# Layer norm of three attentions applied by ScalarE, with a per-token scale and shift

**Profile.** How to read it: one execution, slowest core, us unless ns; L and a number is a source line. 1 busy time by engine, 2 the same in 40 slices (tenths; PEclk the granted TensorE clock), 3 DMA queues, 4 the chain that set the end, 5 groups by cost and what they waited for, 6 DMA issues and landing times.

```text
span 2177.5 us, 43127 instructions
## 1 busy us (share of the span) xinstructions
PE 1791.1 (82%) x14929; PEld 1359.4 (62%) x14929; DVE 1431.4 (66%) x3912; ACT 826.8 (38%) x1388; POOL 426.1 (20%) x530
## 2 busy tenths in 40 slices
PE   6997788879999979971881677768984999999998
PEld 3665355567888856661660434434663988888888
DVE  5775677767767658871333767777877766666764
ACT  2553234423333336630440322215651444444443
POOL 3321233300000023325005134433320000000000
PEclk9998799989999989975995978889996999999999
DMA  2030000000000000410212100000000000000000
GB/s 95 12 131 2 1 2 1 2 1 1 0 0 0 0 15 16 164 58 36 63 39 60 53 1 1 0 10 16 17 2 1 1 1 0 0 0 0 0 0 40
DMA packets 24623, 45.77 MB, mean 21 GB/s; under 512 B 2080, under 2 KB 17056, under 8 KB 23200
## 3 DMA queue, kind: packets, MB, share of 16 engines
q1 hardware_dynamic: 22432, 39.64, 5.2%
q0 software_dynamic: 2048, 4.20, 0.6%
HBM read 34.53 MB, written 9.31 MB: 20 GB/s over the span
## 4 chain that ended last, share of the span: by engine, by line
PE 53%; DVE 20%; issue 10%; DVEq 7%; ACT 4%; POOL 3%; POOLq 1%; DMA 1%; ACTq 0%; SPq 0%
PE psum L120 5%; PE psum L1932 4%; PE psum L122 4%; PE psum L121 4%; PE psum L1180 4%; PE psum L223 3%; PE psum L211 3%; PE psum L199 3%; PE psum L1921 3%; PE psum L193 2%; PE psum L250 2%; DVE psum L435 2%; DVEq L434 2%; DVE work L2013 2%; PE psum L1404 2%
## 5 line engine op out<-in xcount | busy, mean ns | idle before, releaser
L603 POOL TENSOR_TENSOR rstd<-veps,minus_half 128x4 f32<-128x4 f32 x70 | 70.9, 1012 | 1039.9 <-DVE veps L596 735.1
L1972 ACT ACTIVATE work<-psum 128x384 f32<-128x384 f32 (+1 forms) x192 | 102.8, 536 | 274.1 <-PE psum L122 267.2
L433 DVE TENSOR_REDUCE top<-psum 128x16 f32<-128x1024 f32 x128 | 156.1, 1220 | 53.6 <-PE psum L199 52.9
L1932 PE MATMUL psum<-arena_a,work 128*128 128x128 f32 x1408 | 189.2, 276 | 0.0
L366 ACT ACTIVATE work<-psum 128x1024 f32<-128x1024 f32 x128 | 131.4, 1026 | 147.8 <-DVE psum L435 147.0
L557 POOL TENSOR_SCALAR work<-work,const,zero 128x512 f32<-128x512 f32 x240 | 187.3, 801 | 0.0
L2013 DVE TENSOR_TENSOR work<-psum,work 128x384 f32<-128x384 f32 (+1 forms) x192 | 117.6, 612 | 99.8 <-PE psum L122 83.7
L359 ACT ACTIVATE work<-psum 128x512 f32<-128x512 f32 x256 | 138.8, 595 | 113.0 <-PE psum L211 112.7
L1932 PEld LDWEIGHTS psum<-arena_a,work 128*128 128x128 f32 x1408 | 172.9, 192 | 0.2 <-ACT work L1980 0.2
L120 PE MATMUL psum<-f_high,hx_high 128*128 128x448 f32 (+2 forms) x384 | 156.0, 406 | 20.4 <-DVEq L114 20.4
L435 DVE TENSOR_TENSOR psum<-psum,top 128x1024 f32<-128x1024 f32 x128 | 157.8, 1233 | 9.5
(11 more groups left out here) (303 smaller groups left out, 3538.9 us busy)
## 6 DMA issues: line engine op xcount, KB each, us to landing
work<-ctx_t_dram SPq DMA_DIRECT2D x32, 256.0 KB, 2.9
arena_b<-f_w_dram SPq DMA_DIRECT2D x2, 2048.0 KB, 11.6
arena_a<-f_w_dram SPq DMA_DIRECT2D x2, 2016.0 KB, 20.1
arena_a<-f_w_dram SPq DMA_DIRECT2D x2, 1536.0 KB, 10.2
work<-f_b_dram SPq DMA_DIRECT2D x1, 2560.0 KB, 10.7
X<-x_dram SPq DMA_DIRECT2D x1, 2048.0 KB, 12.5
work<-ctx_n_dram SPq DMA_DIRECT2D x8, 256.0 KB, 3.5
out_dram<-X SPq DMA_DIRECT2D x1, 2048.0 KB, 6.3
```

Of the source, the lines that this page charges most:

```text
L1932: last = pe.matmul(k.bank[6][:, 0:P], k.hid3T[n % 2][:, f * P:(f + 1) * P], self.chunks[n][1][:, f, :], start=(n == 0 and f == 0), stop=(n ...
```

**Timings so far.**

| | before |
|---|---|
| time, median of 3 | 2181.46 us |
| profiled execution | 2179.53 us, span 2177.5 us |
| mean granted TensorE clock | 0.917 of full speed |
| TensorE matmul busy | 1791.1 us (82%) |
| VectorE busy | 1431.4 us (66%) |
| ScalarE busy | 826.8 us (38%) |
| GpSimd busy | 426.1 us (20%) |
| x0, 19 to 198 us | PE 172.2, DVE 124.9, ACT 94.6, POOL 56.9 us busy of 179 |
| f0, 198 to 440 us | PE 194.8, DVE 163.9, ACT 86.1, POOL 73.4 us busy of 242 |
| x1, most of it, 770 to 930 us | PE 141.5, DVE 116.9, ACT 88.0, POOL 55.7 us busy of 160 |
| x3, most of it, 1490 to 1625 us | PE 126.8, DVE 106.0, ACT 86.0, POOL 45.2 us busy of 135 |
| norm on VectorE, L420, for x0, x1, x3 | 108 of 128 x 128, mean 349 ns |
| exponential on ScalarE, L366 | 128 of 128 x 1024, mean 1026 ns |
| keeping transposed probabilities on ScalarE, L359 | 256 of 128 x 512, mean 595 ns |

**Task.**

```python
def _layernorm(x, axis=-1, eps=1e-05):
    m = jnp.mean(x, axis=axis, keepdims=True)
    v = jnp.var(x, axis=axis, keepdims=True)
    return (x - m) / jnp.sqrt(v + eps)

# an attention of the kind that is touched (x1); x0 adds a decay to the scores, x3 has no window
q = Q @ Wq + bq ; k = K @ Wk + bk ; v = V @ Wv + bv      # Q = _layernorm(x), K = V = context
scores = jnp.einsum('bhqd,bhkd->bhqk', q, k) / jnp.sqrt(jnp.float32(D_K))
probs = jax.nn.softmax(scores, axis=-1)
out = jnp.einsum('bhqk,bhkd->bhqd', probs, v)
x = x + jnp.tanh(g) * (out @ Wo + bo)
```

**Patch.** In x0, x1 and x3 the norm (x - mean) * rstd is written as x * rstd + (-mean * rstd). VectorE also negates the mean in its statistics, GpSimd multiplies that by rstd after the power, and ScalarE applies scale and shift with four activations per group: for group 0 as its first work, for group 1 at the end of its prologue, for group g+2 ahead of the fourth tile of group g. VectorE's statistics of the next group wait until ScalarE has used the ones before. In f0 the norm stays on VectorE. In all four attentions statistics, power and norm of the group behind the last tokens are left out.

```diff
--- before.py
+++ after.py
@@ -159,8 +159,7 @@
 
         self.nq = nq = 2 if self.rope else 1
         self.s, self.past = k.signals(
-            {n: GROUPS + 1 for n in ("stats", "rstd", "xn")}
-            | {n: GROUPS for n in ("lnT", "hT", "aTp", "aT", "wo", "X")}
+            {n: GROUPS for n in ("stats", "rstd", "xn", "lnT", "hT", "aTp", "aT", "wo", "X")}
             | {n: nq * GROUPS for n in ("q", "QT", "k", "KT")} | {n: GROUPS for n in ("v", "V")}
             | {"kblk": 2 * GROUPS}
             | {n: TILES for n in ("scores", "shifted", "exp", "pv", "attn")} | {n: 2 * TILES for n in ("pT", "PT")}
@@ -351,6 +350,15 @@
                                           src[up * S:(up + 1) * S], ACT.Copy)
                 last.then_inc(s["V"], 1)
 
+        def normalise(n):
+            act.wait_ge(s["rstd"], past["rstd"] + n + 1)
+            if n >= 1:
+                act.wait_ge(s["lnT"], past["lnT"] + n)
+            for c in range(TPG):
+                last = act.activation(k.xn[:, c, :], k.X[:, n * TPG + c, :], ACT.Identity, bias=k.rms[:, c:c + 1],
+                                      scale=k.rstd[:, c:c + 1])
+            last.then_inc(s["xn"], 1)
+
         def turned(t, c):
             for half in range(2):
                 act.wait_ge(s["pT"], past["pT"] + 2 * t + 1 + half)
@@ -381,15 +389,21 @@
                 evacuate(what, g + 1, 1 - gp)
 
         def prologue():
+            if not self.rope:
+                normalise(0)
             for what in ("lnT",) if self.rope else ("k", "lnT", "q"):
                 evacuate(what, 0, 0)
             exp(0, 0)
             evacuate("v", 0, 0)
             exp(1, 1)
+            if not self.rope:
+                normalise(1)
 
         def body(g, gp, first, last):
             for c in range(TPG):
                 t = g * TPG + c
+                if c == 3 and g + 2 < GROUPS and not self.rope:
+                    normalise(g + 2)
                 place(c, "A", g, gp, first, last)
                 turned(t, c)
                 place(c, "B", g, gp, first, last)
@@ -408,21 +422,23 @@
         misc = k.bank[7]
 
         def stats(n):
-            layer_stats(dve, k, n, s["stats"])
+            if not self.rope and n >= 1:
+                dve.wait_ge(s["xn"], past["xn"] + n)
+            layer_stats(dve, k, n, s["stats"], not self.rope)
 
         def normalise(n):
+            if not self.rope:
+                return
             dve.wait_ge(s["rstd"], past["rstd"] + n + 1)
             if not (isinstance(n, int) and n < 1):
                 dve.wait_ge(s["lnT"], past["lnT"] + n)
             for c in range(TPG):
                 x = k.X[:, bass.ds(n * TPG + c, 1), :]
-                dst = k.XH[:, bass.ds(n * TPG + c, 1), :] if self.rope else k.xn[:, c, :]
-                last = dve.tensor_scalar(dst, x, k.mv[:, c, 0:1], k.rstd[:, c:c + 1], ALU.subtract, ALU.mult)
-            if self.rope:
-                dve.drain()
-                for c in range(TPG):
-                    last = dve.tensor_scalar(k.xn[:, c, :], k.XH[:, bass.ds(n * TPG + c, 1), :],
-                                             k.rms[:, c:c + 1], 0.0, ALU.mult, ALU.add)
+                dve.tensor_scalar(k.XH[:, bass.ds(n * TPG + c, 1), :], x, k.mv[:, c, 0:1], k.rstd[:, c:c + 1], ALU.subtract, ALU.mult)
+            dve.drain()
+            for c in range(TPG):
+                last = dve.tensor_scalar(k.xn[:, c, :], k.XH[:, bass.ds(n * TPG + c, 1), :],
+                                         k.rms[:, c:c + 1], 0.0, ALU.mult, ALU.add)
             last.then_inc(s["xn"], 1)
 
         def shift(t, c):
@@ -531,9 +547,9 @@
                 place(c, "C", g, gp, last)
                 if c == 3 and not first:
                     residual(g - 1)
-                if c == 1 and not last:
+                if c == 1 and g + 2 < GROUPS:
                     stats(g + 2)
-                if c == 2 and not last:
+                if c == 2 and g + 2 < GROUPS:
                     normalise(g + 2)
 
         def tail():
@@ -559,14 +575,15 @@
             last.then_inc(s["kblk"], 2 if len(heads) == HB else 1)
 
         def prologue():
-            layer_rstd(pool, k, 0, s, past, self.rope)
+            layer_rstd(pool, k, 0, s, past, self.rope, not self.rope)
             block_keys(0, 0, range(HB // 2))
-            layer_rstd(pool, k, 1, s, past, self.rope)
+            layer_rstd(pool, k, 1, s, past, self.rope, not self.rope)
 
         def body(g, gp, first, last):
             if not last:
                 block_keys(g + 1, 1 - gp, range(HB))
-                layer_rstd(pool, k, g + 2, s, past, self.rope)
+            if g + 2 < GROUPS:
+                layer_rstd(pool, k, g + 2, s, past, self.rope, not self.rope)
 
         run_unrolled(prologue, body, lambda: None)
 
@@ -585,7 +602,7 @@
             load(g, g % 2)
 
 
-def layer_stats(dve, k, n, done):
+def layer_stats(dve, k, n, done, shift=False):
 
     for c in range(TPG):
         dve.bn_stats(k.bn[:, c, :], k.X[:, bass.ds(n * TPG + c, 1), :].rearrange("p a n -> p (a n)"))
@@ -593,14 +610,19 @@
     for c in range(TPG):
         dve.bn_aggr(k.mv[:, c, :], k.bn[:, c, :])
     dve.drain()
+    if shift:
+        dve.tensor_scalar(k.rms[:, :], k.mv[:, :, 0], -1.0, None, ALU.mult)
     dve.tensor_scalar(k.veps[:, :], k.mv[:, :, 1], EPS, None, ALU.add).then_inc(done, 1)
 
 
-def layer_rstd(pool, k, n, s, past, rms=False):
+def layer_rstd(pool, k, n, s, past, rms=False, shift=False):
 
 
     pool.wait_ge(s["stats"], past["stats"] + n + 1)
     last = pool.tensor_tensor(k.rstd[:, :], k.veps[:, :], k.minus_half[:, 0:TPG], ALU.pow)
+    if shift:
+        pool.drain()
+        last = pool.tensor_tensor(k.rms[:, :], k.rms[:, :], k.rstd[:, :], ALU.mult)
     if rms:
         pool.drain()
         pool.tensor_tensor(k.rms[:, :], k.mv[:, :, 1], k.rstd[:, :], ALU.mult)
```

**Estimate beforehand.** TensorE was taken to bound x0, VectorE's chain x1 and x3. Gains of 8.4 us in steady groups and 1.4 at the tails, less 3.3 in prologues, made 6.5 us off: 2174.5 us predicted, range 2164 to 2181.

**Effect.** Change in run time: +0.67%.

The changed kernel takes 2196.45 us, median of 6 runs (2194.40 to 2200.09); the kernel before took 2181.81 us in the 6 runs beside them. The ratio is 1.0067, 95% interval 1.0055 to 1.0080: 14.6 us slower, where 2174.5 us and a gain were forecast.

A forecast was written before the change was run, and what follows sets the result against it.

The forecast's parts named there:

- What bounds the attentions: x0, x1, x3: TensorE almost gapless in x0, so no gain there; VectorE the chain in x1 and x3, about 18.5 us a group.
- The gain per group: Steady groups of x1 and x3: 1.10 us off VectorE, TensorE bounds after about 0.7 us per group; 8.4 us in all.
- The tail: Behind the last tokens of x1 and x3: dropped statistics and norm give perhaps 0.7 us more in each.
- The cost of ScalarE's norm: Four 128-column activations per group at 0.28 us each, 1.1 us in all, into 0.8 to 1 us of idle time.
- The prologues: Start of x0, x1, x3: group 1's keys about 3 us later; 0.4 us plus 0.7 for group 0, 3.3 us lost in all.
- f0, the rotary attention: Rotary attention: TensorE and latencies rule there, so nothing was counted for the dropped statistics and norm.

**Why the prediction was wrong.**

**The main cause was not in the forecast at all: VectorE's loop in the last part lost its place in the instruction stream.** The change took 163 instructions out of VectorE's program ahead of the last part, a mixture of experts whose code it does not touch. The forecast had no term for it: it added up only the attentions. That part's loop of 318 instructions, which had gone round without fetching an instruction, then fetched about five packets of 8 KB in every turn, and VectorE stood at each of five jumps back, 2.79 us in the one that was followed; the tile at the jump took 2.6 to 3.8 us longer each time, 16.1 us in all. TensorE, which needs VectorE's product for its next transposes, waited 2.46 us behind that one, and its mean granted clock over 20 us from there was 0.91 where it had been 1.00. The part took 557.7 us and not 539.8. With 35 idle instructions put back on VectorE, to restore the loop's place modulo 128 instructions, and nothing else altered, the changed kernel took 2180.0 us and not 2196.45, and the part 539.8 us. With 93 idle instructions in the kernel before, norm still on VectorE, the part took 555.4 us and the kernel 2194.5. So the loop cost 16.4 us, more than the whole net loss of 14.6, and the rest of the change comes out about even (ratio 0.9992, 0.9983 to 1.0002), where a gain of 6.5 us was forecast. The steps below say where that went.

The Trainium skill has the mechanism: "Runtime: NRT & Kernel Launch", Instruction fetch mechanics, says that prefetch is purely sequential and that a taken branch to a target outside the current window waits for a transfer of it. The trace agrees as to the stall and where it sits. The page speaks of 16 KiB blocks of 256 instructions; the packets on VectorE's queue here are 8 KB, by which 128 instructions go to a packet, and the measurement decides for this queue. That only the place modulo one packet matters was the working rule: the loop was fast when it began at instruction 3696 or 3568 of the compiled program and slow at 3533 or 3789, where the two slow places are two packets apart. The runs bear the rule out but do not prove it, and what makes one place fit and the other not stays open.

**What bounds the attentions: right.** The forecast said that TensorE bounds x0, so that nothing is won there in its steady groups, and that VectorE's chain bounds x1 and x3. In x0 the offset to the kernel before stays at 4.9 us from tile 3 to tile 31: nothing won. In x1 and x3 the wait of 0.56 us ahead of the key projection vanished.

**The gain per group: right in kind, slightly too large.** 0.7 us for six groups in each of two attentions, 8.4 us, was forecast; 0.65 and 0.61 us were measured, 7.6 us. The scores' wait of 0.26 us for the blocked keys stayed.

**The tail: about right.** 0.7 us was forecast in each of x1 and x3 for the dropped empty group; with that alone done, the profile shows 0.5 us in each, too little for the times to settle (2182.58 against 2181.97 us).

**The cost of ScalarE's norm: undersized.** Four activations were put at 1.1 us, scaled from activations of 512 and 1024 columns. They took 1.65 us:

```profile
L358 ACT ACTIVATE xn<-X,rms,rstd 128x128 f32<-128x128 f32 x96 | 39.3, 482 | 30.2 <-POOL rms L625 30.2
```

A single one takes 482 ns against the 280 ns of the estimate. Scale and shift are both per-partition operands, and the larger activations had neither. "ScalarE: Activation LUTs", What ACT_TABLE_LOAD costs, of the Trainium skill puts 186 ns + 0.833 ns per column and about 93 ns for each such operand, an estimate of 479 ns here; the trace agrees with 482 ns. In the steady groups this cost nothing that shows.

**The prologues: the delay was right, what it costs was undersized.** The forecast had the keys of group 1 about 3 us later, behind the norm on ScalarE, and put what is left of that on the path at 0.4 us, with 0.7 us more for the later norm of group 0: 1.1 us in each of three attentions, 3.3 us. The keys did come 3.1 us later in x0 and 3.6 in x3, counted from the first exponential. But by tile 4 that had cost 3.6 us in x0, 1.2 in x1 and 1.3 in x3 on the same count, three times and more the 0.4; the later norm of group 0 cost 1.3 us in x0 and about nothing in the other two. In all 7.4 us, more than twice the term. The same code with the idle instructions had 4.1 us in x0 up to tile 4, -0.2 in x1 and 1.5 in x3, 5.4 us, so x0 has a loss in both and the size in x1 is not settled; in x3 even the kernel before with idle instructions came 1.6 us later by tile 4, so the 1.3 us there can be scatter.

In x0 TensorE waited 3.94 us for the keys and then ran at a mean clock of 0.61 for 7 us. With the norm of group 1 moved behind the keys the kernel took 2172.9 us against 2180.0, both with the loop at its good place: 7.1 us came back, and that is 9.0 us under the kernel before. x1 and x3 got back 3.3 us each, more than their prologues had lost. In the kernel before, VectorE had waited 1.13 us for the power and spent 1.42 us on the norm in x3 before its next row maximum; with the norm on ScalarE behind the keys, neither stands there, and tile 4 came 3.4 us earlier in x1 and 1.7 us earlier in x3, counted from each part's first exponential, than in the kernel before. The forecast saw TensorE's wait of 2.33 us in the old order and did not ask what the order of ScalarE's queue could win from it.

**f0, the rotary attention, counted as nothing, cost 3.0 us.** The granted clock was 0.54 over ten microseconds of its start where it had been 0.98. Four kernels took 2.8 to 5.1 us longer in f0 than the 239.0 us of the kernel before: the changed one, as it was, with the idle instructions, and with the later norm too, and the one with only the empty group left out. The last has no norm on ScalarE, so f0 lengthens without it too. All four leave out the empty group, and all four ended x0 at another moment (0.6 us earlier to 5.0 us later). The kernel before with idle instructions behind x1 does neither and took 239.5 us. Which of the two moves the clock's low stretch wasn't tried by itself and stays open.

In sum: +17.9 (last part, 16.1 of it at the five jumps) +5.0 (x0) +3.0 (f0) -2.0 (x1) -2.1 (x3) -1.3 (elsewhere) = +20.5 us in the profiled execution, of which the forecast had the gains of x1 and x3 and less than half of the prologues.

**What to carry to other kernels.**

An edit that changes the number of instructions on an engine moves every later loop of that engine in its instruction stream, and a loop that had gone round without fetching can start to refetch itself in each turn (here one loop of VectorE did, and cost 16.4 us); look at the instruction queues' packets inside the loop before and after, and test by adding idle instructions where that engine waits anyway. When a part slows down that the diff doesn't touch, compare the distance of the same instruction from turn to turn, and distrust a releaser that had ended long before. Work moved to another engine stands in that engine's queue in front of whatever follows it: put it behind what others wait for, the keys here (7.1 us), and price it by an instruction with the same kinds of operands.

**What the runs showed of the hardware that was not expected.**

- A jump back on VectorE whose loop is refetched cost 2.79 us of an empty sequencer, with about five 8 KB packets in each turn; the same loop of 318 instructions at another place had no packets at all in 310 us.
- 35 more instructions made a kernel 16.4 us faster (2196.45 to 2180.00 us), and 93 more made one 12.6 us slower (2181.97 to 2194.52 us).
- An activation of 128 columns with scale and shift both per partition takes 482 ns on ScalarE, and four in a row 1.65 us; VectorE did the same four in 1.10 us.
- One wait of TensorE of 3.94 us early in x0 was followed by a mean granted clock of 0.61 for 7 us, where the kernel before had waited 1.23 us and had 1.00, and the same score matmuls took 1.99 us and not 1.09. With the later norm the wait was 2.32 us and they took 1.97 us.
